# Two of VectorE's instructions change places in the steady loop: one low part moves ahead of the attention statistics, the last one behind the first residual

### What does this kernel compute?

```python
# x: (8, 1024, 128)
q, k, v = ln(x) @ Wq.T + bq, ln(x) @ Wk.T + bk, ln(x) @ Wv.T
scores = (q @ k.T) * decay_mask             # lower triangle, 0.96875 ** (i - j)
x = x + ln(scores @ v)
h = silu(ln(x) @ w1.T * s1) * (ln(x) @ w2.T * s2)   # 128 -> 512
h = gelu(h @ h1.T * t1)                             # 512 -> 512, exact gelu
h = gelu(h @ h2.T * t2)                             # 512 -> 512
x = x + ln(h @ w3.T * s3)                           # 512 -> 128
```

### Which lines change?

In the list of VectorE for the steady loop (`body`), the low part of quarter 2 is made directly after `h_a` of quarter 2, ahead of the attention statistics of `ahead2`. The first residual of `ahead2` comes directly after `h_a` of quarter 3, and the low part of quarter 3 behind it. No instruction is added or taken away, and no wait is changed.

```diff
@@ -881,13 +881,12 @@
                 ha_low(ahead1, 1)
                 silu_gate(ahead1, 2)
                 silu_times(ahead1, 2)
-
+                ha_low(ahead1, 2)
                 attn_stats(ahead2)
                 silu_gate(ahead1, 3)
                 silu_times(ahead1, 3)
-                ha_low(ahead1, 2)
+                residual1(ahead2)
                 ha_low(ahead1, 3)
-                residual1(ahead2)
```

### What did one profiled run look like?

How to read it: one execution, slowest core, us unless ns; L and a number is a source line. 1 busy time by engine, 2 the same in 40 slices (tenths; PEclk the granted TensorE clock), 3 DMA queues, 4 the chain that set the end, 5 groups by cost and what they waited for, 6 DMA issues and landing times.

```text
span 457.9 us, 8010 instructions
## 1 busy us (share of the span) xinstructions
PE 436.3 (95%) x2246; PEld 359.3 (78%) x2246; DVE 364.8 (80%) x1075; ACT 321.9 (70%) x584; POOL 265.2 (58%) x220
## 2 busy tenths in 40 slices
PE   6698998999999999999999999999999999999893
PEld 6576876878887887878788887888888788887682
DVE  4877889878888887888888788888888787877525
ACT  3656576777777777777776777778777778767662
POOL 2565176767656576765656676565657665444442
PEclk9989999999999999999999999999999999999998
DMA  8300012121121112112111211212111210100101
GB/s 296 107 1 24 10 61 70 47 92 49 47 92 46 46 46 92 46 46 92 46 55 49 80 46 46 92 46 72 58 54 46 84 57 1 46 1 0 49 0 49
DMA packets 25879, 26.17 MB, mean 57 GB/s; under 512 B 3328, under 2 KB 20096, under 8 KB 25600
## 3 DMA queue, kind: packets, MB, share of 16 engines
q1 hardware_dynamic: 25280, 25.49, 16.7%
q10 hardware_dynamic: 576, 0.41, 0.4%
HBM read 17.71 MB, written 4.25 MB: 48 GB/s over the span
## 4 chain that ended last, share of the span: by engine, by line
PE 83%; DVE 6%; issue 3%; POOL 3%; ACT 3%; DMA 1%; POOLq 0%; DVEq 0%; SPq 0%; ACTq 0%
PE ps_h L1119 45%; PE ps_z L1119 18%; PE ps_att L1076 3%; PE ps_att L1087 3%; PE ps_att L1097 3%; PE ps_att L1089 2%; PE ps_z L1060 2%; PE ps_att L1068 2%; PE ps_att L1045 1%; PE ps_z L1045 1%; POOL rstd L363 1%; DVE h_a L807 1%; DMA x_in<-in_x 1%; DVE gate L799 1%; DVE x L788 1%
## 5 line engine op out<-in xcount | busy, mean ns | idle before, releaser
L545 ACT ACTIVATE h_g<-ps_h,scales 128x512 f32<-128x512 f32 x127 | 87.3, 687 | 60.8 <-PE ps_h L1119 60.4
L1119 PE MATMUL ps_h<-hb_hi,w_hi 128*128 128x512 f32 (+1 forms) x256 | 101.9, 398 | 1.7 <-ACT hc_hi L547 1.7
L1119 PE MATMUL ps_h<-ha_lo,w_hi 128*128 128x512 f32 x256 | 100.5, 393 | 1.3 <-DVE ha_lo L727 0.8
L1119 PE MATMUL ps_h<-ha_hi,w_hi 128*128 128x512 f32 x256 | 101.7, 397 | 0.0
L1119 PE MATMUL ps_h<-hb_lo,w_hi 128*128 128x512 f32 (+1 forms) x256 | 99.4, 389 | 0.0
L369 POOL TENSOR_TENSOR hc_lo<-h_g,hc_hi 128x512 fp32r<-128x512 f32 x47 | 60.6, 1289 | 51.4 <-DVE ha_lo L727 25.7
L363 POOL TENSOR_TENSOR rstd<-var_eps,neg_half 128x4 f32<-128x4 f32 x47 | 47.6, 1012 | 36.8 <-DVE var_eps L724 35.1
L369 POOL TENSOR_TENSOR hb_lo<-h_g,hb_hi 128x512 fp32r<-128x512 f32 x48 | 61.3, 1288 | 6.9 <-ACT hb_hi L547 6.9
L727 DVE TENSOR_TENSOR ha_lo<-h_a,ha_hi 128x512 fp32r<-128x512 f32 x61 | 54.2, 889 | 11.4 <-ACT ha_hi L533 10.9
L533 ACT ACTIVATE ha_hi<-h_a 128x512 fp32r<-128x512 f32 x64 | 40.7, 636 | 27.9 <-DVE h_a L807 27.9
L1119 PEld LDWEIGHTS ps_h<-ha_lo,w_hi 128*128 128x128 f32 x256 | 48.1, 188 | 12.2 <-DVE ha_lo L727 1.7
(11 more groups left out here) (172 smaller groups left out, 801.1 us busy)
## 6 DMA issues: line engine op xcount, KB each, us to landing
rows_all<-rows SPq DMA_DIRECT2D x13, 512.0 KB, 3.6
x_in<-in_x SPq DMA_DIRECT2D x15, 256.0 KB, 2.8
x_late<-x SPq DMA_DIRECT2D x15, 256.0 KB, 2.3
out<-result SPq DMA_DIRECT2D x15, 256.0 KB, 2.6
xT<-in_xT SPq DMA_DIRECT2D x13, 256.0 KB, 3.0
w_raw<-in_ffn_w SPq DMA_DIRECT2D x2, 1024.0 KB, 9.0
w_raw<-in_ffn_w SPq DMA_DIRECT2D x1, 512.0 KB, 6.1
x_in<-in_x SPq DMA_DIRECT2D x2, 128.0 KB, 3.2
```

What stands on the lines that cost most here:

```text
L545: nc.scalar.activation(h_g[m][:], ps_h[m % 2][:], ACT.Gelu, scale=s_m).then_inc(done, 1)
L1119: return nc.tensor.matmul(out, w, half if exact else half.bitcast(F32), start=start, stop=stop)
```

### How long did it take before?

| | before |
|---|---|
| time, median of 3 runs | 459.31 us |
| the profiled execution's own time | 459.74 us |
| its span | 457.9 us |
| TensorE matmul, busy | 436.3 us (95%) |
| VectorE, busy | 364.8 us (80%) |
| ScalarE, busy | 321.9 us (70%) |
| GpSimd, busy | 265.2 us (58%) |
| share of TensorE in the chain that ended last | 83% |
| in one pass: `ha_hi` of quarter 2 made by ScalarE | 216.51 us, for 0.63 us |
| in it: attention statistics begin on VectorE | 217.05 us, after 0.57 us idle |
| in it: TensorE begins the product with quarter 3 of `ha_lo` | 223.04 us |
| in it: TensorE begins the product with quarter 3 of `hc_lo` | 225.06 us |

### Did it help?

The kernel now needs 0.82% more time.

The changed kernel takes 463.25 us (median of 4 runs, 462.21 to 463.75) against 459.35 us (4 runs) for the kernel before: a ratio of 1.0082, 95% interval 1.006 to 1.0103. It is slower by 3.9 us. Its profiled execution took 464.24 us with a span of 462.4 us; the one of before took 459.74 us, with a span of 457.9 us.

What follows compares the result with a forecast made beforehand. TensorE was taken to bound the steady loop. A new stall of about 0.7 us plus 0.0 to 0.15, less the old 0.4 us gap, gave +0.3 to +0.5 us in 12 passes, about +4 us: 463.3 us, range 456 to 467.5.

Steps and rivals of the forecast that it cites:

- The moved low part was said to end 0.55 us behind xsT: VectorE, ahead of the attention statistics: low part ready at 217.14, GpSimd busy with xsT until 218.36, low part ends near 218.9.
- Half of the delay: VectorE's statistics begin 1.85 us later; var_eps's 0.9 us wait absorbs half, so h_a of quarter 3 comes 0.9 to 1.0 later.
- The stall on the last low part of `ha`: After the residual, low part lasts until about 223.7 instead of 222.47; TensorE wants it at 223.04: new stall about 0.7 us.
- The old gap: TensorE's wait for the last quarter of hc_lo from VectorE, 5.6 us in 14 waits, 0.4 us a pass, goes.
- its own delay: GpSimd's hc_lo of quarter 2, 1.3 us, starts behind the last low part and adds 0.0 to 0.15 us.
- The forecast of +0.3 to +0.5 us in 12 passes: Net of new stall, hc_lo delay and closed old gap in the passes with xsT work, 12 of 13: about +4 us.

### Why was the prediction right?

**The main cause.** The kernel became 3.9 us slower (463.25 us for 459.35) because the low part that was moved ahead of the attention statistics becomes ready while GpSimd runs its 1.68 us xsT instruction (an addition that makes an input of the retention), and waits for its end: it takes 1.73 us in place of 0.68 to 0.74, and everything that VectorE does behind it comes later. With that one GpSimd instruction cut to 4 of its 512 columns, the same low part took 0.69 us, and the same change made the kernel 4.7 us faster (453.81 us for 458.51 us, the kernel before with the same cut). The sign of the change turns with that one instruction.

**The moved low part was said to end 0.55 us behind xsT.** It did: 220.74 us for xsT's end at 220.19, in one pass of the steady loop. It had been read off one low part of the kernel before, which had taken 1.36 us and ended 0.55 us behind a GpSimd instruction, and a small VectorE instruction had ended just behind another. The Trainium skill, in "SBUF — State Buffer", section "Who interferes with whom", states that a VectorE instruction with two SBUF inputs contends with a GpSimd instruction that reads SBUF. It also states that the port pair that the two share is an exclusive lock, and that the order of issue decides who blocks. The trace agrees: the low part was ready at 218.97 us, 0.46 us after xsT had begun, and took 1.73 us, for 0.69 us with xsT out of the way. The gate instruction, which reads one of its inputs from PSUM, kept its 0.68 us at 216.85 us, while GpSimd ran the multiplication ahead of xsT (216.34 to 218.43 us).

**Half of the delay was to be absorbed.** The low part was to push the attention statistics 1.85 us back, and `h_a` of quarter 3 behind them by 0.9 to 1.0 us only, as `var_eps`, the last small instruction of the statistics, had waited 0.9 us for GpSimd before. The statistics came 1.78 us later. On the clock of the kernel before, `h_a` of quarter 3 ended at 221.95 us (223.78 less 1.83), for the 222.0 forecast and 221.08 before. `var_eps` took 0.29 us, for 1.19 us before.

**The stall on the last low part of `ha`.** Forecast: ready near 223.7 us, where TensorE wants it at 223.04 us, a stall of 0.7 us. Measured on the same clock: 223.58 us, a stall of 0.59 us and another 0.11 us at the product behind it, 0.7 us in all.

**The old gap was sized wrongly.** The forecast let an old wait of TensorE go, the one for the last quarter of `hc_lo`. Its 5.6 us in 14 waits of weight loads were taken as 0.4 us of TensorE's time a pass. The products show less: the last product of `hc_lo` began 0.43 us behind the one before it in place of 0.23 us, and the next one another 0.1 us late, 0.3 us in all. In this stretch a weight load begins 0.23 us ahead of its product when nothing is awaited (224.40 for 224.63 us), so part of its wait costs nothing: the load for that last product waited 0.46 us, and the product came 0.20 us late. With the gap quite closed, in the changed kernel with xsT cut short, the stretch of the eight products of `hc` took 1.82 us for 2.12. In the changed kernel it takes 1.92, so 0.2 us of the 0.3 came back; the stretch of the eight products of `ha` ahead of it grew by 0.7 (2.55 for 1.85). The net in this pass is +0.5 us.

**A wait that the prediction left out.** GpSimd makes the `hc_lo` of quarter 2 behind the last low part of `ha`; it was priced only by its own delay (0.0 to 0.15 us; it cost nothing). But it now runs when VectorE wants to make `hc_lo` of quarter 3, and VectorE's takes 1.22 us in place of 0.67. On the changed kernel's own clock it ended at 227.33 us, and TensorE began that product at 227.42, 0.01 us late, and the next one 0.07 us late. So it cost 0.1 us a pass at most beside the stall before it.

**The sum.** The forecast of +0.3 to +0.5 us in 12 passes, about +4 us, met +3.9 us. Only one kind of pass had been read, and there are two in turn, a shorter and a longer one. The change adds 0.3 to 0.5 us to the shorter passes (26.7 for 26.2 to 26.4 us) and 0.1 to 0.3 us to the longer ones (26.8 to 26.9 for 26.5 to 26.7), on average 0.32 us (26.76 for 26.44). That the mean lay near the forecast is partly luck: the gain from the old gap was put too large (0.4 us for 0.2) and the passes of the other kind too dear, and the two errors point opposite ways. Why the passes alternate was not looked into.

**The two halves were not told apart.** The prediction priced the moved low part and the early residual only together. The low part alone makes the kernel 8.4 us slower, the residual alone 1.2 us, both together 3.9 us. The early residual costs a little where it stands alone, as it delays the last low part; behind the pushed h_a it fills 0.70 us in which VectorE would otherwise wait for ScalarE's high part, and so saves about 5 us (463.25 us for 468.65; 4.5 us if each is taken against the runs of the kernel before beside it).

### What carries over to other kernels?

Before an instruction of VectorE that reads two operands from SBUF is moved into an idle slot, look at what GpSimd runs in that slot: here a low part of 0.7 us, moved to a slot with 0.57 us of idle time, took 1.73 us, since xsT ran beside it. Price a move by the moment at which each result is wanted on the bounding engine, one after the other, and let a stall at the first of them give time to the next; summing all waits overstates. Take the cost of a wait from the spacing of the products, not from the idle time of the weight loads ahead of them.

### What did the runs show of the hardware?

With an instruction waiting on each engine, the two took turns here: the waiting low part of VectorE ended 0.55 us behind GpSimd's xsT, and GpSimd's next instruction, though listed as started at 220.21 us, took 1.68 us in place of 1.30. So an instruction that the timeline shows as busy may in fact be one that waits, and busy time rises on both engines with no work added (14.3 us on VectorE, 4.1 us on GpSimd, 269.3 for 265.2). A `var_eps` of only 4 elements a partition waited like an instruction of 512: it took 1.19 us behind GpSimd's instruction, 0.29 us without.
